# Context keys and values by seven block products instead of eight, and norm sums turned by transposes

## The diff under test

Two units of weights (`low`, `high`, `low2`, `high2`: halves of the 512 inputs for two heads or two groups) and two halves of the tokens form a 2 x 2 by 2 x 2 block product. It is now computed with seven block products of two matmuls each (a `step`) instead of eight, from sums of the token blocks (`folds`, VectorE, four subtractions of 128 x 1024) and of the weights (`ws`, GpSimd, four per block). Where PSUM was only copied, results are now also added: in `l0x` by VectorE as it reads the bank, in `l0f` by GpSimd after ScalarE's copy. `l0x` has 56 steps (5 before, 6 in each tile, 3 after) for the values of groups 4 to 7, `l0f` 28 (4 before, 3 in each of the eight tiles) for the keys of groups 5 and 6, and `l1a` 8 whole units (keys of group 7). `l0x` ends with 16 spins (10 before); `l0f` has 2 in each tile and 5 in the last (8 and 15 in the last two before). The stage `l0a` also loads one more block of weights. In `l3x` four transposes take the place of the four products with the strided identity.

```diff
 # l3x, TensorE and ScalarE
                         for q in range(4):
-                            mm = pe.matmul(po2[:, 4 * q:4 * q + 4], sums[:, q * P:(q + 1) * P], m.ident[:, 0:P:32], start=True, stop=True)
+                            mm = pe.transpose(po2[:, q * P:(q + 1) * P], sums[:, q * P:(q + 1) * P], m.ident[:, :])
...
-                                             po2[:, 0:2 * T].rearrange("p (q h j) -> p h j q", h=2, j=2),
+                                             po2[:, 0:512:32].rearrange("p (q h j) -> p h j q", h=2, j=2),
 # l0f, TensorE
                     if not last(n):
                         pe.wait_ge(zT_ready, n + 1)
                         f.turn(pe, n + 1)
-                        for g in filled(n)[:-1]:
-                            fill.unit(pe, g)
-                        fill.unit(pe, filled(n)[-1], 0, KC - 1)
+                    for i in filled(n)[:2]:
+                        step(i)
                     pe.wait_ge(f.xT_ready, n + 3 if not last(n) else n + 2)
-                    if n >= T - 2:
-                        pe.wait_ge(zT_ready, n + 1)
-                        spin(pe, m, f.pt, 8 if n == T - 2 else 15)
+                    pe.wait_ge(zT_ready, n + 1)
+                    spin(pe, m, f.pt, 5 if n == T - 1 else 2)
                     pe.wait_ge(zg_ready, n + 2)
                     for k in range(KC):
                         mm = pe.transpose(f.pt[:, k * P:(k + 1) * P], zg[:, k * P:(k + 1) * P], m.ident[:, :])
                     mm.then_inc(z_turned, 1)
-                    if not last(n):
-                        fill.unit(pe, filled(n)[-1], KC - 1, KC)
+                    step(filled(n)[-1])
 # l0f, ScalarE
                     if not last(n):
                         f.act(act, n + 1, 1 - u)
-                        for g in filled(n)[:-1]:
-                            fill.copy_act(act, g)
+                    for i in filled(n)[:2]:
+                        read(i)
                     act.wait_ge(top_ready, n + 2)
                     nc.scalar.activation(e[:, :], sc[:, 0, :], ACT.Exp, bias=ntop[:, :]).then_inc(e_ready, 1)
                     act.wait_ge(z_turned, n + 2)
                     nc.scalar.copy(zT[:, :, :], f.pt[:, :].rearrange("p (k t) -> p k t", k=KC)).then_inc(zT_ready, 1)
-                    if not last(n):
-                        fill.copy_act(act, filled(n)[-1])
+                    read(filled(n)[-1])
 # l0x, GpSimd, before its tiles
                 f.roots(pool)
+                weight_sums(0, (0, 1))
                 for c in range(KC):
                     scaled(0, 0, c)
+                    if c < 2:
+                        weight_sums(0, (2 + c,))
 # l0x, TensorE
+                def step(e):
+
+                    q, k = place(e)
+                    pair, t = q // KC, q % KC
+                    if e:
+                        pe.wait_ge(seven.read, e + 1)
...
+                    if e < 7 and k in seven.FOLD:
+                        pe.wait_ge(folded, {3: 3, 5: 4, 7: 5, 4: 5}[k])
+                    if k in seven.SUM:
+                        pe.wait_ge(seven.mixed, 4 * pair + seven.SUM[k] + 2)
+                    for c in range(2):
+                        weights = ws[:, seven.SUM[k], c, :] if k in seven.SUM else raw(pair, k == 7, c if k == 1 else 2 + c)
+                        mm = pe.matmul(bank[:, :], seven.tokens(k, c)[:, t * P:(t + 1) * P], weights,
+                                       start=c == 0, stop=c == 1)
+                    mm.then_inc(seven.ready, 1)
...
                         if c == KC - 1:
-                            filled(n, 1, 1)
+                            step(within(n) + 3)
...
                         turn(n, u, c, 3)
-                        filled(n, *LAID[c])
+                        step(within(n) + (4 if c == KC - 1 else c))
                     projected(n)
-                    filled(n, 2, 1)
+                    step(within(n) + 5)
                     attend(n)
...
                     keys(0, 0, c)
                     queries(0, 0, c)
                     if c < BEFORE - 2:
-                        fill.unit(pe, HELD + 2 + c)
+                        step(2 + c)
                 over(pe, body)
-                fill.unit(pe, within(T))
-                fill.unit(pe, within(T) + 1)
+                step(within(T))
                 means(T - 1)
-                fill.unit(pe, within(T) + 2)
+                step(within(T) + 1)
                 variances(T - 1)
-                fill.unit(pe, within(T) + 3)
-                spin(pe, m, f.pt, 10)
+                step(within(T) + 2)
+                spin(pe, m, f.pt, 16)
 # l0x, VectorE
+                def read(e):
+
+                    q, k = place(e)
+                    dve.wait_ge(seven.ready, e + 2)
+                    i, src = {1: (1, None), 2: (0, 1), 3: (1, 1), 5: (2, 1), 7: (3, 2), 4: (2, 2), 6: (1, 1)}[k]
...
+                    if k == 1:
+                        ins = nc.vector.tensor_copy(outs[:, i, :], bank[:, :])
+                    else:
+                        ins = nc.vector.tensor_tensor(outs[:, i, :], outs[:, src, :], bank[:, :], ALU.add)
+                    if k == 4:
+                        ins = nc.vector.tensor_tensor(outs[:, 1, :], outs[:, 1, :], bank[:, :], ALU.add)
+                    ins.then_inc(seven.read, 1)
...
                         if c and not last(n):
                             scales(n + 1, 1 - u, c - 1)
-                        if c == 1:
-                            fill.copy(dve, within(n))
+                        read(within(n) + (4 if c == KC - 1 else c))
                     mixers(n)
-                    fill.copy(dve, within(n) + 2)
+                    read(within(n) + 5)
```

More of the change, by code:

```diff
@@ L2503, in stage_l0_ffn @@
         ahead = Ahead(nc, st, m)
-        fill = Fill(nc, st, m, w_fill_keys, w_fill_values, HELD_X, HELD_F, 2)
+        seven = Seven(nc, st, m, KC, (1, 2, 3, 4, 5, 6, 7))
+        outs = st.sb("outs", [P, 7, 512])
+        ws = st.sb("ws", [P, 2, 4, 2, DH])
+        banks = [st.ps(f"seven{i}", [P, 512]) for i in range(2)]
+        wk7_loaded, summed = st.dma_sem("wk7_loaded"), st.sem("seven_summed")
+        FIRST = HELD // FILL + 1
+        STORED = (1, 3, 5, 6)
+        JOINS = {1: (), 2: ((1, 0),), 3: ((2, 0),), 4: ((0, 2, 3),), 5: ((4, 2), (3, 4)), 6: ((5, 0),), 7: ((6, 4),)}
         qT = st.sb("qT", [ROUTER, P])
@@ L2532, in _ @@
                 sp.dma_start(wb[:], w_b).then_inc(loaded, 16)
-                for g in range(HELD_X, HELD_F):
-                    fill.store(sp, g)
-                fill.finish(sp)
+                for q in range(KC):
+                    for i, second, half, add in ((1, 0, 0, 0), (3, 1, 1, 4), (5, 0, 1, 5), (6, 1, 0, 6)):
+                        sp.wait_ge(summed, 7 * q + add + 2)
+                        seven.store_keys(sp, FIRST + q // 2, 2 * (q % 2) + second, half, outs[:, i, :], STORED.index(i))
+                    if q == 1:
+                        sp.dma_start(m.kvT[:, :, 1, 0:GH * DH], w_fill_keys[GROUPS - 1]).then_inc(wk7_loaded, 16)
@@ L2537, in _, with weight_sums, half @@
+                seven.finish(sp)
+                sp.wait_ge(wk7_loaded, 16)
             @block.gpsimd
             def _(pool):
-                f.roots(pool)
-                f.residual(pool, ahead)
+                def weight_sums(q, parts):
+                    def half(second, k):
+                        col = (q // 2) * GH * DH + (2 * (q % 2) + second) * DH
+                        return m.kvT[:, 2 * k:2 * k + 2, 1, col:col + DH]
+                    low, high, low2, high2 = half(0, 0), half(0, 1), half(1, 0), half(1, 1)
+                    w = ws[:, q % 2]
+                    for i in parts:
+                        if i == 0 and q >= 2:
+                            pool.wait_ge(seven.ready, seven.at(q - 2, 6) + 2)
+                        if i in (1, 3):
+                            pool.wait_ge(seven.mixed, 4 * q + (2 if i == 1 else 3))
+                        dst, a, b, op = {0: (w[:, 0], low2, high2, ALU.add), 1: (w[:, 1], w[:, 0], low, ALU.subtract),
+                                         2: (w[:, 2], low, low2, ALU.subtract), 3: (w[:, 3], high, w[:, 1], ALU.subtract)}[i]
+                        nc.gpsimd.tensor_tensor(dst, a, b, op).then_inc(seven.mixed, 1)
@@ new lines, in joins @@
+                def joins(steps):
+                    for e in steps:
+                        q, k = e // 7, e % 7 + 1
+                        for i, (dst, *src) in enumerate(JOINS[k]):
+                            x, y = src if len(src) == 2 else (dst, src[0])
+                            if i == 0:
+                                pool.wait_ge(seven.read, e + 2)
+                            pool.wait_ge(summed, 7 * q + {2: 0, 3: 1, 4: 2, 5: 3, 6: 5, 7: 6}[k] + i + 1)
+                            nc.gpsimd.tensor_tensor(outs[:, dst, :], outs[:, x, :], outs[:, y, :], ALU.add).then_inc(summed, 1)
@@ new lines, in _ @@
+                weight_sums(0, (0, 1))
```

(183 more changed lines are left out.)

88 lines of the change are left out of this document (41 added, 47 removed).

## The computation

```python
x = x + _L0_attn_ref(_layernorm(x), ...)
x = x + _L0_xattn_ref(_layernorm(x), ctx_4096, ...)   # linear attention: softmax of q and of k, k v, then q
x = x + _L0_ffn_ref(_layernorm(x), ...)               # routed stage: scores, top experts, gate, two products
x = x + _L1_attn_ref(_layernorm(x), ...)
x = x + _L1_xattn_ref(_layernorm(x), ctx_4096, ..., L1_xattn_Wk, L1_xattn_Wv, ...)
...
x = x + _L3_xattn_ref(_layernorm(x), ctx_4096, ...)   # q and k divided by their root mean square
# L1_xattn:  K = ctx @ Wk, V = ctx @ Wv   (1024 tokens, 512 in, 8 groups x 512 out each)
# L3_xattn:  var = mean(q ** 2) per head; q = q * rsqrt(var + EPS) * w
```

## Baseline

| | |
|---|---|
| median of 3 runs | 3918.92 us (3915.51 to 3919.32) |
| profiled execution | 3916.77 us, its span 3914.9 us |
| granted TensorE clock, mean | 0.992 |
| busy: PE, DVE, ACT, POOL | 96%, 63%, 36%, 20% |
| `l0x`, first to last TensorE work | 551.5 to 908.9 us |
| `l0f`, first to last TensorE work | 911.3 to 1050.9 us |
| PE busy in 620 to 660 us, in 920 to 960 us | 39.68 of 40, 39.93 of 40 |
| DVE busy in 620 to 660 us | 27.13 of 40 |

### One profiled run, no edit

One profiled execution on the slowest core, in us unless ns is written; L12 is line 12 of the kernel. 1 busy time (PEld: TensorE's weight loads), 2 busy tenths in 40 slices (PEclk: granted clock), 3 DMA queues, 4 the chain that ended last, 5 costly groups with the idle time before them and its releaser, 6 DMA issues. The chain is left out here.

```text
span 3914.9 us, 53194 instructions
## 1 busy us (share of the span) xinstructions
PE 3760.4 (96%) x20024; PEld 2165.7 (55%) x20024; DVE 2475.0 (63%) x4155; ACT 1398.3 (36%) x2547; POOL 772.8 (20%) x733
## 2 busy tenths in 40 slices
PE   8999989999998999999999999899999999999998
PEld 3444434444565677775677744555555455555564
DVE  0889976652376555558758478777677465655563
ACT  2988845552242211212123435221111233333332
POOL 1111112220002444436211211221122110000000
PEclk9999999999999999999999999999999999999999
DMA  5111121102103333202010022100100201111110
GB/s 196 56 42 41 57 85 36 41 30 81 46 15 133 130 108 119 101 24 79 1 73 1 26 103 60 53 22 22 44 22 22 72 1 38 38 38 44 40 37 25
DMA packets 133975, 215.52 MB, mean 55 GB/s; under 512 B 42576, under 2 KB 95057, under 8 KB 123105
## 3 DMA queue, kind: packets, MB, share of 16 engines
q1 hardware_dynamic: 133728, 212.19, 15.5%
HBM read 168.12 MB, written 44.04 MB: 54 GB/s over the span
## 5 line engine op out<-in xcount | busy, mean ns | idle before, releaser
L1345 PE MATMUL l3a_po<-l3a_wo,l3a_cT 128*128 128x512 f32 x512 | 229.5, 596 | 1.2 <-ACT l3a_cT L1546 1.2
L1345 PEld LDWEIGHTS l3a_po<-l3a_wo,l3a_cT 128*128 128x128 f32 x512 | 95.6, 190 | 119.9 <-issue 115.5
L851 DVE TENSOR_TENSOR x<-x,l1x_po 128x512 f32<-128x512 f32 (+1 forms) x154 | 88.4, 582 | 88.4 <-PE l1x_po L642 87.6
L1126 POOL TENSOR_TENSOR l3x_ws<-l3x_wq 128x256 f32<-128x256 f32 x16 | 14.6, 913 | 581.0 <-DMA l3x_wo<-in_L_xattn_Wo 377.8
L1229 PE MATMUL l3x_pj<-kvT,l3x_ws 128*128 128x512 f32 x256 | 120.4, 602 | 2.3 <-DVE l3x_qT L1676 2.2
L1229 PE MATMUL l3a_pj<-kvT,l3a_ws 128*128 128x512 f32 x256 | 120.5, 604 | 0.8 <-ACT l3a_saves L1488 0.8
L1345 PE MATMUL l3x_po<-l3x_wo,l3x_cT 128*128 128x512 f32 x256 | 115.3, 593 | 0.7 <-ACT l3x_cT L1546 0.7
L1345 PE MATMUL l3x_pc<-l3x_wo,l3x_cT 128*128 128x512 f32 x256 | 115.2, 593 | 0.0
L2849 POOL TENSOR_TENSOR l0x_q<-l0x_q,l0x_qi 128x512 f32<-128x512 f32 x64 | 65.4, 1044 | 229.3 <-DVE l0x_qi L3134 229.3
L2388 DVE TENSOR_SCALAR_CACHE_REDUCE l0a_keep<-l0a_keep,l0a_scalars 128x1376 uint16<-128x1376 uint16 x64 | 105.4, 1646 | 3.6 <-DVE l0a_scalars L2394 1.5
L1643 DVE TENSOR_TENSOR l3a_part<-l3a_raw,l3a_sinq 64x512 f32<-64x512 f32 x128 | 102.3, 799 | 4.0
(11 more groups left out here) (674 smaller groups left out, 8980.4 us busy)
## 6 DMA issues: line engine op xcount, KB each, us to landing
l1x_kb<-l1x_keys SPq DMA_DIRECT2D x32, 512.0 KB, 4.5
l1x_vb<-l1x_values SPq DMA_DIRECT2D x32, 512.0 KB, 3.3
l1x_keys<-l0a_kv SPq DMA_DIRECT2D x40, 256.0 KB, 2.0
fill_wk<-in_L_xattn_Wk SPq DMA_DIRECT2D x8, 1024.0 KB, 6.3
kvT<-in_L_xattn_Wv SPq DMA_DIRECT2D x8, 1024.0 KB, 5.5
l1x_values<-l0a_kv SPq DMA_DIRECT2D x32, 256.0 KB, 2.3
l1x_wq<-in_L_xattn_Wq SPq DMA_DIRECT2D x8, 1024.0 KB, 6.1
l1x_sbias<-in_L_xattn_bias SPq DMA_DIRECT2D x8, 1024.0 KB, 7.1
```

What stands on the lines that cost most here:

```text
L851: nc.vector.tensor_tensor(dst, dst, src, ALU.add).then_inc(added, 1)
L1345: mm = pe.matmul(outs[t % 2][:, :], cT[:, h, t * P:(t + 1) * P], wo[:, u, h, :], start=h == 0, stop=h == GH - 1)
```

## Measured

New time over old: 1.0091, so slower.

The kernel became slower: 3953.11 us median (3951.81 to 3957.01) against 3919.09 us (3915.51 to 3919.32), each over four runs, a ratio of 1.0091 with a 95% interval of 1.0073 to 1.0108. That is 34 us more. In the two profiled executions the spans are 3950.4 and 3914.9 us, 35.5 us apart.

What follows compares the result with a forecast made beforehand. TensorE was taken to bound the kernel nearly everywhere, with waits eating the 20 us of saved work. Linear attention +3, routed stage +9 and last attention -7 summed to +5 us: 3924 us, range 3908 to 3933.

Steps and rivals of the forecast that it cites:

- within 0.2%: Whole kernel: the outcome of a time within 0.2% of before, given chance 0.48.
- Routed stage: Exponential behind ScalarE's copy, TensorE idle, a whole step behind the transpose: +9 us over eight tiles.
- about 2 us: Routed stage: TensorE idles this long, as the exponential comes no earlier while two steps end when the unit ended.
- +0.3 to +0.7 in tiles 0 to 5: Routed stage: cost in us in these tiles, beside +2.6 in tile 6 and +3.2 in tile 7.
- Head of the linear attention: Ahead of the tiles, the fourth step needs a weight sum GpSimd makes only after its first scaling: +5 us.
- two GpSimd operations of about 2 us each: Ahead of the linear attention's tiles: these stand before the fourth step, +5 us.
- Tiles of the linear attention: A tile's last step waits for VectorE to read the one before: 0.9 us for each of seven tiles, +6.
- End of the linear attention: Behind the tiles, four units shrink to three steps; the last addition comes some 8 us earlier.
- Last attention: Four transposes replace eight instructions, 16 times on a full TensorE: -7 us.
- The rival: Both stages: slack hides the waits, most of the 20 and 7 us arrive, 3895 us; over 0.2% faster given 0.2.
- the 20 us of products: Linear attention 112 to 96 us, routed stage 51 to 48: 20 us less TensorE work, expected to be eaten by waits.

## Looking back

### Why the prediction was wrong

**The measured outcome, and its main cause.** The kernel took 3953.1 us where 3924 (3908 to 3933) was predicted and "within 0.2%" was held likeliest. The main cause is in the routed stage: ScalarE's exponential of the gate stands behind its copies of two block products, so the gated product comes late and TensorE waits for it, 23.8 us over eight tiles. With the exponential moved ahead of the two copies and nothing else changed, the kernel took 3922.3 us: 30.8 of the 34 us. The second fault is in the linear attention: a weight sum on GpSimd stands behind a scaling that VectorE releases late. With that sum moved ahead, the kernel took 3945.0 us; with both moved, 3914.6.

**Routed stage, predicted +9 us, measured +25.8.** The mechanism was named: the exponential stands behind the copies, TensorE idles about 2 us a tile, and a whole step stands behind the transpose where a quarter unit stood. The step that failed is the idle time "about 2 us", taken from the old chain at its old durations and at full clock. It was 2.98 us at the median, and two costs were put at nothing.
- GpSimd's new additions hold up VectorE. The multiplication right behind the exponential took 1.14 us at the median for 0.23, since it began behind an addition of 1.26 us. With those additions cut to one column it was back at 0.226 us, the wait fell from 23.8 to 15.9 us (2.07 in each tile but the last, as forecast), and the router time (first router product of the stage to the last) from 139.3 to 126.0 us. The Trainium skill, page "SBUF — State Buffer", section "Who interferes with whom", states that a VectorE instruction with two SBUF inputs contends with a GpSimd instruction that reads SBUF, and that the one issued second is blocked until the first ends. The multiplication has two such inputs, and the trace agrees (1017.51 + 1.14 against 1017.31 + 1.26).
- The granted clock falls. Behind waits of 2.7 to 3.7 us, TensorE ran at the lower of its two levels (1.2 and 2.4 GHz) for part of five of the eight tiles: a step of 1.88 us took 2.8 to 3.4, and the router time had a mean clock of 0.95 against 1.00 before. With idle products in the wait the chain was as long and the clock 1.00, and the router time was 6.7 us shorter.

These two are the whole miss. With the additions cut to one column, and the clock at 1.00 with them, the stage took 149.9 us against 140.9 before: +9.0, the sum that was forecast, with +0.3 to +0.7 in tiles 0 to 5 as forecast too. Of the 16.8 us above that, 13.3 are in the router time: 6.7 the clock (idle products), and 6.6 VectorE held up (in the trace its two short instructions of the chain took 6.6 us more over the first seven tiles). The other 3.5 are in the last tile and around it. The order is still what lets them cost anything: with the exponential first the same additions stand there and the wait is 0.64 us a tile at most, the clock stays at 1.00, and the router time is 115.1 us, 4.9 under before.

**Head of the linear attention, predicted +5, measured +15.** The wait was foreseen (the fourth step needs a sum that GpSimd makes only after its first scaling), as "two GpSimd operations of about 2 us each". It was 10.9 us. The step that failed is the start of that wait: I set it against VectorE's old list and not against TensorE, which reached the step at 570.2 us, before VectorE had given the scale (575.7). The scaling took 2.89 and the sum 2.33 us, and the step ran at the lower clock, 3.75 for 1.98 us. With the sum moved ahead, 9.9 of the 15.0 us came back. No term held the rest. In the trace the second step of the head waits 4.89 us for VectorE (0.78 before the change), whose read of the first step stands behind two of the new token sums; no run took these away, so that cause is read from the trace and not shown by a run.

**Tiles of the linear attention, predicted +6, measured +5.5.** Right, and by the mechanism named: the last step waits for VectorE's read of the one before, 0.99 to 1.59 us in six tiles and 0.15 in the seventh (0.9 forecast for each).

**End of the linear attention, predicted -8, measured -8.7.** Right.

**Last attention, predicted -7, measured -6.4** in the changed kernel's trace and 6.3 with the transposes alone on the kernel before. Right.

**What no term covered.** From the last attention's projections to the end the changed kernel lost 3.3 us. The transposes alone lost none there. TensorE waits 5.9 to 6.3 us at the entry of the last block in each of the six kernels with the block products, and 3.2 in the two without; no instruction in the profile accounts for this wait, and its cause stays open. The stretches that the change doesn't touch also differ by a few us from kernel to kernel with the places where the clock falls: in the first 50 us of the second layer's last block it was 0.86 after the change (1800 to 1850 us) and 0.97 before (1768 to 1818), though that block is the same in both. From the second layer's first attention to the last attention's projections that made +2.3 us here. Why it falls there in one kernel and not in another was not tried.

**The rival** (waits hidden by slack that was misread, 3895 us) had no part. With both faults mended TensorE was busy 21 us less than with the transposes alone (3732.5 for 3753.7), so the 20 us of products are gone as forecast. (A step took 1.72 us from its start to the next product's, 1.7 forecast; the 3.4 us for a unit in a chain, from which that came, stands in none of the rows shown with it, which have 3.70 for eight instructions.) The kernel was still at 3914.6 and not below 3912.8, where the transposes alone stand: the two stages together were only 3.6 us shorter than before, as waits in the head and the tiles took the rest, and the last block and the untouched stretches gave those back.

### What to carry to other kernels

Ask of every instruction that fills a gap what stands behind it on the engine that empties its bank: a copy that waits for a filling product must not stand ahead of the short link of a chain that the tile waits for. Here the order of two ScalarE instructions was worth 31 us.

Price a new wait on TensorE in three parts, not one: the wait itself, what the added work on another engine does to the instructions of the chain, and the products behind it at the lower clock. And before a sum is given to GpSimd, see which VectorE instruction will begin inside it. In this kernel the last two parts made 16.8 of the 25.8 us by which the routed stage grew.

### What the runs showed of the hardware that I had not expected

Three short VectorE instructions that began behind a GpSimd `tensor_tensor` took until that one ended: the multiplication of 64 columns 1.14 us for 0.226, in another order a `tensor_scalar` of 64 columns 1.27 for 0.25, and one of a single column 2.29 for 0.15, when GpSimd made a sum of 1024 columns. The last of them, with that sum:

```profile
553.05 2.29 DVE L161 SCALAR_TENSOR_TENSOR norm_shift<-norm_mv,norm_rstd 128x1 f32<-128x1 f32 x1 [0.44 <-POOL norm_rstd L173]
...
552.98 2.34 POOL L2958 TENSOR_TENSOR l0x_ws<-kvT 128x1024 f32<-128x1024 f32 x1
```

Not every VectorE instruction is held: in the same trace a copy out of PSUM that began at 556.39 us, inside a GpSimd sum of 555.40 to 558.67, took its usual 0.68 us. And GpSimd is held in its turn: a scaling that began 0.16 us behind one of VectorE's folds of 1024 columns took 2.89 us, where the same two instructions took 2.05 in the kernel before.

With GpSimd's additions cut, waits of up to 2.1 us a tile left TensorE's clock at 1.00 through the router time. Of the eight waits of 2.07 to 3.69 us after the change, five were followed by a step at the lower clock (those of 2.72, 2.98, 2.98, 3.39 and 3.69 us) and three were not (2.07, 2.98 and 2.99). With the weight sum moved ahead in the linear attention eight waits of the same lengths stood in the routed stage, and that of 3.38 us was followed by a step at full clock: the length of the wait alone does not tell. Ten more idle products in the wait were enough to keep the clock at 1.00 in the router time.

Fewer columns did not make a product cheap in the last attention: four products with 4 columns (eight instructions) held TensorE 0.98 us, four transposes with 128 columns (four instructions) 0.59; in the other half of the 16 turns it was 0.81 and 0.44.
